# Adding the transposed adjacency on TensorE instead of GpSimd in a two-layer graph network

### What does this kernel compute?

```python
def _L0_gnn_ref(x, W, U, w_scale):
    Ws = 0.5 * (W + jnp.swapaxes(W, -1, -2))
    A = jax.nn.sigmoid(U @ U.T)
    K = Ws * A[None, :, :]
    deg = jnp.maximum(K.sum(axis=-1), EPS)
    d = jax.lax.rsqrt(deg)
    K = K * d[:, :, None] * d[:, None, :]
    return w_scale * jnp.einsum('bnm,bmc->bnc', K, x)

def _L1_gnn_ref(inp, adj, W, a):
    h = jnp.einsum('bnf,fo->bno', inp, W)
    lh = jax.nn.leaky_relu(h, negative_slope=ALPHA)
    e = (lh @ a[:F_OUT, 0])[:, :, None] + (lh @ a[F_OUT:, 0])[:, None, :]
    dj = M_MIX * adj + (1.0 - M_MIX) * e
    attention = jax.nn.softmax(jnp.where(dj > 0, dj, NEG_INF), axis=1)
    return jax.nn.relu(jnp.einsum('bij,bjo->bio', attention, h))

h = jnp.maximum(_layernorm(x, axis=-1), 0.0)
x = x + _L0_gnn_ref(h, adj, L0_gnn_U, L0_gnn_w_scale)
h = jnp.maximum(_layernorm(x, axis=-1), 0.0)
x = x + _L1_gnn_ref(h, adj, L1_gnn_W, L1_gnn_a)
```

### What does the change do?

The additions leave GpSimd. For every piece of at most four blocks (512 columns, 40 pieces a batch) TensorE multiplies the identity with the tile of W and then with the tile of W^T into one PSUM bank, and VectorE gates the piece out of PSUM into `k_rows`. The two banks for this were used by the gates at the start, which now have only the other two. Six rows (0 to 5) are made a batch ahead, at j = 10 to 15; rows 6 to 15 are made with the rows of layer 0. The leaky ReLU, an instruction of VectorE in place, is now the function of ScalarE's copy out of PSUM.

```diff
+K_IN = {4: 6, 6: 7} | {r: r for r in range(UNIT, TILES)}
+AHEAD_AT = {10: 0, 11: 1, 12: 2, 13: 3, 14: 4, 15: 5}
+EARLY, LATE = slice(0, 2), slice(2, None)
...
 def gpsimd
-            def sum_unit(b, n):
...
-                nc.gpsimd.tensor_tensor(k_rows[:, at:at + w], p[:, 0:w], p[:, w:2 * w], ALU.add).then_inc(s_sum, 1)
...
 def vector
-            def k_unit(b, n):
...
+            def make_k(b, r, some=slice(None)):
+                for n, c0, c1 in pieces_of(r, some):
...
+                    dve.wait_ge(s_sum, PIECE_AT[-1] * b + n + 1)
...
+                    nc.vector.tensor_tensor_reduce(k_rows[:, K_AT[r] + at:K_AT[r] + at + w], sum_bank(n)[:, 0:w],
+                                                   gate[:, GATE_AT[r] + at:GATE_AT[r] + at + w],
+                                                   0.5, 0.0, ALU.mult, ALU.add,
+                                                   deg_part[:, col:col + 1]).then_inc(s_k, 1)
...
             def step(b, l0, more):
+                    if rows and rows[0] in K_IN:
+                        make_k(b + 1, K_IN[rows[0]])
+                    if more and j in AHEAD_AT:
+                        make_k(b + 2, AHEAD_AT[j], EARLY)
                     logits(b, j)
...
-                    if l0 and j == TILES - 1:
-                        leaky(b + 1)
...
+                    if more and j in AHEAD_AT:
+                        make_k(b + 2, AHEAD_AT[j], LATE)
...
-                if more:
-                    make_k(b + 2, [0])
...
-                if more:
-                    make_k(b + 2, [1])
...
 def scalar
-                                         ACT.Copy).then_inc(s_drained, 1)
+                                         ACT.Prelu, alpha=SLOPE).then_inc(s_drained, 1)
...
 def tensor
+            def sum_row(b, r, some=slice(None)):
+                for n, c0, c1 in pieces_of(r, some):
...
+                    pe.wait_ge(s_pair[u % PAIR_SLOTS], 16 * (len(UNITS) // PAIR_SLOTS * b + u // PAIR_SLOTS + 1))
+                    if PIECE_AT[-1] * b + n >= 2:
+                        pe.wait_ge(s_k, PIECE_AT[-1] * b + n - 1)
...
+                    pe.matmul(sum_bank(n)[:, 0:w], ident, p[:, a:a + w], start=True, stop=False)
+                    pe.matmul(sum_bank(n)[:, 0:w], ident, p[:, whole + a:whole + a + w], start=False,
+                              stop=True).then_inc(s_sum, 1)
...
             def step(b, l0, more):
                     for r in rows[1:]:
+                        if r in K_IN:
+                            sum_row(b + 1, K_IN[r])
                         row(b + 1, r)
+                    if more and j in AHEAD_AT:
+                        sum_row(b + 2, AHEAD_AT[j], LATE)
...
+                    if l0 and ROWS_AT.get(j + 1, [0])[0] in K_IN:
+                        sum_row(b + 1, K_IN[ROWS_AT[j + 1][0]])
+                    if more and j + 1 in AHEAD_AT:
+                        sum_row(b + 2, AHEAD_AT[j + 1], EARLY)
```

More of the change, by code:

```diff
@@ L30 @@
 TINY = 1e-12
+SLOPE = 0.2
 STEEP = 2.0 ** 100
@@ L73 @@
 W_STEP = W_OUT + 2
-GATE_TURNS_BY = np.cumsum([-(-(TILES - r) // 4) for r in range(TILES)]).tolist()
-W_GATES = sum(-(-(TILES - r) // 4) for r in range(TILES))
+PIECES = [-(-(TILES - r) // 4) for r in range(TILES)]
+PIECE_AT = np.cumsum([0] + PIECES).tolist()
+W_GATES = PIECE_AT[-1]
 assert W_GATES % 2 == 0 and W_STEP % 2 == 0
@@ L82 @@
            8: [15, 16], 9: [17]}
[L83 to L90, removed]
+K_IN = {4: 6, 6: 7} | {r: r for r in range(UNIT, TILES)}
+AHEAD_AT = {10: 0, 11: 1, 12: 2, 13: 3, 14: 4, 15: 5}
+AHEAD_ROWS = len(AHEAD_AT)
+EARLY, LATE = slice(0, 2), slice(2, None)
+assert sorted([*AHEAD_AT.values(), *K_IN.values()]) == list(range(TILES)) and W_GATES % 2 == 0
 J_AGG, J_X1, J_CENTER, J_NORM, J_TURN, J_NEXT = 10, 11, 12, 13, 14, 14
@@ L145, in gnn_program @@
         acc1 = ctx.enter_context(nc.psum_tensor("acc1", [P, 2 * CHUNK], F32))
-        exps = ctx.enter_context(nc.psum_tensor("exps", [P, 2 * CHUNK], F32))
+        sums = ctx.enter_context(nc.psum_tensor("sums", [P, 2 * CHUNK], F32))
         work = ctx.enter_context(nc.psum_tensor("work", [P, 2 * CHUNK], F32))
@@ L178, in gnn_program @@
         s_norm = sem("ln_normed")
-        s_leaky = sem("leaky_made")
         s_begun = sem("logits_begun")
@@ L202, in bank, with sum_bank, pieces_of, sums_by @@
             return work[:, (n % 2) * CHUNK:(n % 2 + 1) * CHUNK]
-        def gate_bank(k):
-            two = work if k % 4 < 2 else exps
-            return two[:, (k % 2) * CHUNK:(k % 2 + 1) * CHUNK]
+        def sum_bank(n):
+            return sums[:, (n % 2) * CHUNK:(n % 2 + 1) * CHUNK]
+        def pieces_of(r, some=slice(None)):
+            return [(PIECE_AT[r] + k, r + 4 * k, min(r + 4 * k + 4, TILES)) for k in range(PIECES[r])[some]]
+        def sums_by(b, n):
+            r, _, c1 = UNITS[n]
+            return PIECE_AT[-1] * b + PIECE_AT[r] + -(-(c1 - r) // 4)
         def tch(ap):
@@ L234, in load_pairs_behind @@
                     if n + PAIR_SLOTS < len(UNITS):
-                        sp.wait_ge(s_sum, len(UNITS) * b + n + 1)
+                        sp.wait_ge(s_sum, sums_by(b, n))
                         load_pair(b, n + PAIR_SLOTS)
                     elif not last:
-                        sp.wait_ge(s_sum, len(UNITS) * b + n + 1)
+                        sp.wait_ge(s_sum, sums_by(b, n))
                         load_pair(b + 1, n + PAIR_SLOTS - len(UNITS))
@@ L259, in step @@
                     if l0:
-                        load_pairs_behind(b + 1, [n for r in ROWS_AT.get(j, []) for n in SUM_IN.get(r, [])], not more)
+                        for r in ROWS_AT.get(j, []):
+                            if r in K_IN:
+                                load_pairs_behind(b + 1, UNITS_OF[K_IN[r]], not more)
                     if j >= 2:
                         load_adjt_behind(b, j - 2, not l0)
-                    if more:
-                        load_pairs_behind(b + 2, SUMS_AHEAD_AT.get(j, []), False)
+                    if more and j in AHEAD_AT:
+                        load_pairs_behind(b + 2, UNITS_OF[AHEAD_AT[j]], False)
                     if j == J_CENTER and more:
@@ L288, in _ @@
                 load_adjt(0, j)
+            load_pairs_behind(1, UNITS_OF[1], False)
             sp.wait_ge(s_x1, 1)
             load_x(1)
-            load_pairs_behind(1, range(len(UNITS_OF[0]), AHEAD), False)
+            for r in range(2, AHEAD_ROWS):
+                load_pairs_behind(1, UNITS_OF[r], False)
             for b in range(BATCH - 2):
@@ L300, in _ @@
         def _(pool):
-            def sum_unit(b, n):
[L303 to L319, removed]
-                nc.gpsimd.tensor_tensor(k_rows[:, at:at + w], p[:, 0:w], p[:, w:2 * w], ALU.add).then_inc(s_sum, 1)
-            def sum_row(b, r):
-                for n in UNITS_OF[r]:
-                    sum_unit(b, n)
             def invert_degree(b, r):
@@ L330, in invert_degree, with row @@
                                         ALU.pow).then_inc(s_deg, 1)
-            def row(b, r, units):
+            def row(b, r):
                 if r >= 2:
                     invert_degree(b, r - 2)
-                for n in units:
-                    sum_unit(b, n)
             def add_layer0(b):
@@ L393, in step @@
                         for r in ROWS_AT.get(j, []):
-                            row(b + 1, r, SUM_IN.get(r, []))
+                            row(b + 1, r)
                     if j == 2:
@@ L403, in step @@
                             normalize(2 * (b + 1) + 1)
-                    if more:
-                        for n in SUMS_AHEAD_AT.get(j, []):
-                            sum_unit(b + 2, n)
                 if more:
@@ L421, in _ @@
             center(0, x_in[:, :])
-            sum_row(0, 0)
             normalize(0)
-            sum_row(0, 1)
-            sum_row(0, 2)
             for r in range(2, TILES + 2):
-                if r + 1 < UNIT:
-                    sum_row(0, r + 1)
-                row(0, r, UNITS_OF[r + 1] if r + 1 in range(UNIT, TILES) else [])
+                row(0, r)
             pool.wait_ge(s_cst, 16)
-            sum_row(1, 0)
             add_layer0(0)
             center(1, x1_next)
-            sum_row(1, 1)
             normalize(1)
-            sum_row(1, 2)
-            sum_row(1, 3)
             pool.wait_ge(s_filled, work_base(0) + W_XN + 2)
             center(2, x_in[:, :])
-            sum_row(1, 4)
             normalize(2)
-            sum_unit(1, AHEAD - 1)
             for b in range(BATCH - 2):
@@ L450, in _ @@
         def _(dve):
-            def k_unit(b, n):
[L453 to L463, removed]
+            def make_k(b, r, some=slice(None)):
+                for n, c0, c1 in pieces_of(r, some):
+                    if c0 == r and r >= UNIT:
+                        if r == UNIT:
+                            dve.wait_ge(s_filled, work_base(b) + TURN_AT[UNIT])
+                        dve.wait_ge(s_mm0, TILES * b + r - UNIT + 1)
```

(99 more changed lines are left out.)

6 lines of the change are left out of this document (removed).

### What did one profiled run look like?

How to read it: one execution, slowest core, us unless ns; L and a number is a source line. 1 busy time by engine, 2 the same in 40 slices (tenths; PEclk the granted TensorE clock), 3 DMA queues, 4 the chain that set the end, 5 groups by cost and what they waited for, 6 DMA issues and landing times.

```text
span 1209.8 us, 12437 instructions
## 1 busy us (share of the span) xinstructions
PE 855.8 (71%) x3888; PEld 363.7 (30%) x3888; DVE 841.3 (70%) x1386; ACT 836.1 (69%) x1418; POOL 873.7 (72%) x454
## 2 busy tenths in 40 slices
PE   7793589665894759855896649946697568967564
PEld 3341234222341324312342314413242133423111
DVE  3632685689748886598857897488875889474562
ACT  5352468864787659964798648876589547995894
POOL 5967887789967898598868899678876878632202
PEclk9897689877997979978998879969899779986877
DMA  5766467666777766775677666777577746442561
GB/s 215 278 229 276 163 222 295 245 251 228 255 273 288 265 234 239 282 280 197 236 274 295 239 227 247 285 267 277 218 277 262 265 178 239 167 173 105 226 244 52
DMA packets 48625, 286.29 MB, mean 237 GB/s; under 512 B 5408, under 2 KB 7584, under 8 KB 21920
## 3 DMA queue, kind: packets, MB, share of 16 engines
q1 hardware_dynamic: 48560, 285.50, 63.5%
HBM read 281.28 MB, written 4.19 MB: 236 GB/s over the span
## 4 chain that ended last, share of the span: by engine, by line
POOL 26%; PE 24%; ACT 18%; DVE 17%; issue 7%; DMA 6%; POOLq 0%; SPq 0%; ACTq 0%; DVEq 0%
POOL k_rows L320 9%; PE acc L935 8%; PE acc L860 7%; DVE adjt L499 6%; POOL deg_inv L329 6%; ACT adjt L714 6%; PE work L839 6%; ACT adjt L722 5%; ACT left L631 4%; POOL ln_var L358 4%; DMA x_in<-x_rows 3%; DMA pair<-adj_pairs 2%; DVE k_rows L460 2%; DVE shift L517 2%; POOL x_norm L360 2%
## 5 line engine op out<-in xcount | busy, mean ns | idle before, releaser
L320 POOL TENSOR_TENSOR k_rows<-pair 128x1024 f32<-128x1024 f32 (+1 forms) x192 | 402.4, 2106 | 27.4 <-PE work L839 25.1
L499 DVE CUSTOM_DVE_ANT_0 adjt<-adjt,src_row 128x2048 f32<-128x2048 f32 x128 | 370.8, 2897 | 46.6 <-ACT src_row L695 31.4
L935 PE MATMUL acc<-adjt,weighed 128*64 128x512 f32 x1024 | 294.5, 705 | 108.3 <-ACT weighed L732 107.0
L329 POOL TENSOR_TENSOR deg_inv<-deg,minus_half 128x1 f32<-128x1 f32 x128 | 203.5, 1592 | 99.1 <-DVE deg L474 99.0
L714 ACT ACTIVATE adjt<-adjt,edge 128x2048 f32<-128x2048 f32 x128 | 255.5, 1996 | 27.7 <-DVE edge L510 23.0
L722 ACT ACTIVATE adjt<-adjt,shift 128x2048 f32<-128x2048 f32 x128 | 255.5, 1996 | 0.1
L460 DVE CUSTOM_DVE_ANT_0 k_rows<-k_rows,gate 128x1024 f32<-128x1024 f32 (+1 forms) x192 | 215.9, 1162 | 52.5 <-POOL k_rows L320 52.5
L860 PE MATMUL acc<-k_rows,scaled 128*64 128x512 f32 (+3 forms) x640 | 185.5, 589 | 68.9 <-ACT scaled L641 68.9
L860 PE MATMUL acc<-left,scaled 128*64 128x512 f32 (+3 forms) x576 | 158.7, 539 | 28.7 <-ACT scaled L641 28.5
L631 ACT ACTIVATE left<-work 128x512 f32<-128x512 f32 (+3 forms) x288 | 148.4, 521 | 34.8 <-PE work L839 34.7
L839 PE MATMUL work<-cst,k_rows 128*128 128x128 f32 x960 | 147.4, 285 | 14.2 <-ACT left L631 7.1
(11 more groups left out here) (66 smaller groups left out, 837.8 us busy)
## 6 DMA issues: line engine op xcount, KB each, us to landing
adjt<-adj_t SPq DMA_DIRECT2D x128, 1024.0 KB, 5.7
pair<-adj_pairs SPq DMA_DIRECT2D x80, 1024.0 KB, 5.3
pair<-adj_pairs SPq DMA_DIRECT2D x16, 896.0 KB, 4.4
pair<-adj_pairs SPq DMA_DIRECT2D x16, 768.0 KB, 6.3
pair<-adj_pairs SPq DMA_DIRECT2D x16, 640.0 KB, 4.0
pair<-adj_pairs SPq DMA_DIRECT2D x16, 512.0 KB, 3.6
pair<-adj_pairs SPq DMA_DIRECT2D x16, 384.0 KB, 3.2
x_in<-x_rows SPq DMA_DIRECT2D x8, 512.0 KB, 5.1
```

The lines of the kernel that those rows point to most:

```text
L320: nc.gpsimd.tensor_tensor(k_rows[:, at:at + w], p[:, 0:w], p[:, w:2 * w], ALU.add).then_inc(s_sum, 1)
L329: nc.gpsimd.tensor_tensor(deg_inv[:, r:r + 1], deg[:, r:r + 1], minus_half[:, r:r + 1], ALU.pow).then_inc(s_deg, 1)
L499: nc.vector.tensor_tensor_reduce(a, a, src_row[:, :], -0.8, 3.0e38, ALU.add, ALU.min, low[:, j:j + 1]).then_inc(s_t, 1)
L935: m = pe.matmul(chunk_of(acc1, q), weighed[j % 2][:, :], adjt[j % ADJT_SLOTS][:, q * CHUNK:(q + 1) * CHUNK], start=(j == 0), stop=False)
```

### How long did it take before?

| | before |
|---|---|
| time, median of 3 runs | 1217.27 us (1211.90 to 1221.96) |
| the profiled execution, its time | 1211.67 us |
| its span | 1209.8 us |
| TensorE busy (matmul) | 855.8 us, 71% |
| VectorE busy | 841.3 us, 70% |
| ScalarE busy | 836.1 us, 69% |
| GpSimd busy | 873.7 us, 72% |
| granted TensorE clock, mean | 0.866 |
| chain that ended last: GpSimd / TensorE / ScalarE / VectorE | 26% / 24% / 18% / 17% |

### What did the forecast say?

TensorE bounds j = 1 to 9, VectorE and ScalarE lead at j = 10 to 15, a chain through VectorE, GpSimd and a load ends the step. 1217 + 168 + 20 + 45 = 1450 us, range 1370 to 1520.

### What happened to the run time?

The kernel now needs 21.4% more time.

The changed kernel takes 1478.20 us (median of 4 runs, 1477.50 to 1478.68) against 1217.72 us before: ratio 1.214, 95% interval 1.209 to 1.219. It is slower by about 260 us. The profiled execution took 1478.09 us with a span of 1476.3 us.

What follows compares the result with a forecast made beforehand.

Steps and rivals of the forecast that it cites:

- six steps of +28 us: Six steps that also make rows ahead: net +28 us each, 168 us in the sum.
- the seventh with what follows +20: Seventh step, which makes no rows ahead: about +20 us.
- the start +45: Before the first step: 38 us of sums between the gates and another 38 us after, some +45 us.
- The price of a product, 0.95 us: Identity product of 512 columns on TensorE, priced from the gate products: 1.05 us each, about 0.95 us at full clock.
- +26 us in the full stage: At j = 1 to 9, TensorE already full: rows 6 to 15, 55 blocks, add 26 us.
- +16 us at j = 10 to 15, and 14 us less at a step's end: Rows 0 to 5: 38 us against some 20 us free, +16 us; GpSimd sums, load, gate pairs, leaky ReLU go, 14 us.
- the 8.9 us that were to go: At the step's end: GpSimd's sums and the load between them, 8.9 us, would leave the chain.
- The strongest way to the other side: Identity product at half price, GpSimd's waits go: near 1205 us; chances: faster by over 1% 0.04, within 1% 0.03.
- 32 us a batch fit into idle TensorE time: At half price, a batch's products, 32 us, fit TensorE's idle part, some 45 us in a step of 140 us.

### Why was the prediction right, and which of its terms were off?

The main cause of the slowdown is TensorE's own time for the identity products, 0.86 us for 512 columns at full clock, of which two fifths (55 of 136 blocks) land where TensorE had almost nothing free and the others where its free time took them up only in part. Three measurements carry that. The same products added to the old kernel as idle work, reading a tile that is there anyway and writing banks that nobody reads, made it 237 us slower (1213.9 to 1450.8 us). With the second product of each piece left out and every bank, wait and order kept, the changed kernel fell from 1478.2 to 1327.2 us; with no addition at all it took 1165.8 us: 161 us for the first product, with the hand-over through PSUM that comes with it, and 151 us for the second alone. And leaving out the second product in rows 6 to 15 alone saved 84.8 us: about 10.5 us a step came off (170.9 to 160.3), and the third step's stage of j = 1 to 9 (from its first gather of layer 1 to its last layer-0 product, the full stage below) got 10.9 us shorter. The changed kernel took 27 us more than the old one with idle products, although its GpSimd is relieved: 10 us at the start and 3.1 us in each of six steps. This remainder was not taken apart; in the third step the changed kernel's chain runs three times from a sum through VectorE's gate to the logits behind it (at 675.07, 683.98 and 703.51 us), which makes the hand-over a likely part of it, not a shown one.

- **Forecast 1450 us, measured 1478.2.** Its terms were six steps of +28 us (measured 29.8, from 141.1 to 170.9), the seventh with what follows +20 (17.1), and the start +45 (70.6). The mechanism, a TensorE that has no room for the products, was right, and the start is the term that was mis-sized. That the step came within 2 us is in part luck: its two halves were off by -5.9 and +8.6 us (below), and the two errors nearly cancel.
- **The price of a product, 0.95 us: the busy time of the old kernel's gate products, 29.5 us for 28, times a clock of about 0.9.** It is 0.86 us, and the clock does not explain the difference: over the gate products (7.30 to 38.60 us) the granted clock on record is 1.00. The old kernel's records of them in order of time (start us, us, what):

```profile
7.42 3.78 PE L981 MATMUL work<-src_row 128*128 128x512 f32 x4 [7.42 <-DMA src_row<-u_t]
11.00 2.27 PE L981 MATMUL exps<-src_row 128*128 128x512 f32 x4
13.11 1.88 PE L981 MATMUL work<-src_row 128*128 128x512 f32 x4
14.82 1.67 PE L981 MATMUL exps<-src_row 128*128 128x512 f32 x4
```

  Four records are two products. From start to start the first two, after 7.42 us of idle time, took 3.58 us; the pair at 13.11 us took 1.71, 0.86 us each, as the identity products do. The 29.5 us hold the slow first pair and count twice the time in which one group of records still runs and the next has begun. With 0.86 us a batch is 58 us of TensorE, not 65. That the identity product would be priced like a 128-wide float32 product, and not like the 64-wide gathers that run in pairs (four of 512 columns in 1.94 us), was right. The Trainium skill, in "TensorE: Matmul & The Clock Gate", section "Step-by-step: what each phase is for", says that throughput is one column per cycle; an estimate by its 2.4 GHz is 0.21 us for 512 columns. The trace of these float32 products shows 0.86 us, four times that, and the measurement decides.
- **"+26 us in the full stage".** The mechanism held: TensorE was busy 59.47 of 63.93 us there and is now busy 83.45 of 84.06. Its work grew by 24.0 us, less than 26 by the price, and the 4.5 us that had been free took a part: +20.1 us.
- **"+16 us at j = 10 to 15, and 14 us less at a step's end".** Together +2 was forecast and +10.6 measured, from the end of the full stage to the next step's first gather; idle products in the old kernel alone made this part 7.9 us longer (76.0 to 83.9). TensorE's work there grew by 31.5 us only, though the products of rows 0 to 5 are 35 us at 0.86 us: its other work got shorter as the granted clock went from 0.78 to 0.95 (the products into `acc` from 25.84 to 21.63 us). Cut at VectorE's first instruction that writes `edge` (552.78 us in the old kernel, 719.51 us in the changed one), the part ahead of it went from 49.8 to 66.4 us (+16.6, with one gate pair and the leaky ReLU already off it), the part behind it, up to the next step's first product, from 22.2 to 15.8 us (-6.5). The step that failed here is the 8.9 us that were to go with two sums on GpSimd and the load between them. They stand in the chain of the old kernel, but beside and behind the next step's first product, not ahead of it. That product, from TensorE's records in order of time (start us, us, what, in brackets the idle time before it):

```profile
575.02 3.59 PE L860 MATMUL acc<-k_rows,scaled 128*64 128x512 f32 x8 [9.72 <-ACT scaled L641]
```

  The two sums ran from 574.53 to 575.50 us and from 580.46 to 583.48 us, the load between them. They lay beside TensorE's products in the full stage, where work nearly as long ran anyway, so taking them away could not shorten the step's end. With no addition on any engine the full stage fell by 2.4 us (63.9 to 61.5) and the whole step by 7 us only (141.1 to 134.0).

  What the end did gain can be read off the chain. The old kernel:

```profile
552.78 1.79 DVE edge L505
...
556.73 1.14 DVE k_rows L460
557.88 1.25 DVE k_rows L460
559.14 1.14 DVE ln_var L488
560.30 1.35 DVE ln_var L490
561.72 4.90 POOL ln_var L358
566.69 2.40 POOL x_norm L360
569.09 2.88 POOL left L382
571.97 2.57 POOL deg_inv L329
```

  and the same stretch of the changed kernel:

```profile
719.51 1.93 DVE edge L470
...
723.58 1.14 DVE ln_var L453
724.74 0.19 DVE ln_var L455
...
725.00 4.98 POOL ln_var L339
730.05 1.90 POOL x_norm L341
731.95 2.30 POOL left L363
734.25 0.53 POOL deg_inv L312
...
735.26 3.68 PE acc L837 x8
```

  A gate pair of VectorE (2.4 us) is gone, and what VectorE and GpSimd no longer do side by side got shorter: 1.35 to 0.19, 2.57 to 0.53, and about half a microsecond each for the two wide GpSimd instructions between them (`x_norm`, 2.40 to 1.90, and `left`, 2.88 to 2.30).

- **"The start, some +45 us".** It was 70.6. The estimate counted the products of rows 0 to 5 of the first two batches, twice 38 us, and left out those of rows 6 to 15 of the first batch, 26 us by its own price, which also run before the first step. The changed kernel's trace has 248 records of identity products ahead of its first gather, those of all 62 pieces: 93 us at 0.86 us for 512 columns. The idle products alone made the start 60.4 us longer (156.0 to 216.4). The other 10 us were not taken apart; two waits stand on the changed kernel's chain. The gates now also wait for the constants that hold the identity (first gate at 14.60 us, at 7.42 us in the old kernel), and one load of adjacency is waited for in TensorE's order. From the changed kernel's chain:

```profile
4.82 9.64 DMA cst<-consts
14.60 3.40 PE work L964 x4
...
163.88 13.91 DMA pair<-adj_pairs
```

- **The strongest way to the other side: at half the price it would end near 1205 us.** The price was not half, and the time given for that case was wrong too. With half the product work, the kernel took 1327.2 us, 9% slower than before. "32 us a batch fit into idle TensorE time", taken as some 45 us in a step (the old kernel's third step had 39.6), compares sums over a step; in the full stage, where 55 of the 136 blocks land, 4.5 us were free, and one product a piece brought 12 us of work there, which made the stage 8.6 us longer (63.9 to 72.5).
- **Freeing GpSimd.** It was 72% busy and held the largest share of the chain (26%), but without any addition at all the kernel was only 48 us faster than before (1165.8 against 1213.9 us), while the leaky ReLU in ScalarE's copy, put alone into the old kernel, already gave 9 us (ratio 0.992, interval 0.990 to 0.995). TensorE's own work bounds the full stage whoever adds: without any addition it was busy 59.6 of that stage's 61.5 us. Outside it the loads of the adjacency come next on the chain (16.7, 9.4 and 9.1 us in single waits).

### What carries over to other kernels?

Moving work to another engine is priced by the stage in which it lands: take that engine's free time stage by stage, since 40 us free in a step of 140 were worth little when 4.5 of them lay where two fifths of the work went. A price is read from start to start in order of time, not from busy times of groups added up: here 0.86 us against 1.05. A row of the chain that ended last names work that something waited for, but not the gain from removing it: see first whether the next product on the limiting engine really starts after it. What a relief can bring at most can be had in one run, by leaving the work out altogether; here it was 48 us, with the change's other edits in it, where the additions on TensorE cost 161 us with one product a piece and 312 us with two.

### What did the runs show of the hardware that was not expected?

Some of VectorE's instructions took far longer while GpSimd added. The logits of layer 1 on VectorE, in the kernel before:

```profile
L499 DVE CUSTOM_DVE_ANT_0 adjt<-adjt,src_row 128x2048 f32<-128x2048 f32 x128 | 370.8, 2897 | 46.6 <-ACT src_row L695 31.4 <-DMA adjt<-adj_t 14.3 <-issue 0.2
L517 DVE TENSOR_TENSOR shift<-low,edge 128x1 f32<-128x1 f32 x128 | 86.1, 672 | 3.0
```

and in the changed kernel:

```profile
L464 DVE CUSTOM_DVE_ANT_0 adjt<-adjt,src_row 128x2048 f32<-128x2048 f32 x128 | 302.1, 2361 | 22.0 <-DMA adjt<-adj_t 12.7
L482 DVE TENSOR_TENSOR shift<-low,edge 128x1 f32<-128x1 f32 x128 | 25.1, 196 | 3.0
```

The mean fell from 2897 to 2361 ns, and that of a subtraction of one column from 672 to 196 ns. Not every one was slower: the medians are the same in both kernels (2293 and 2292 ns, 160 and 159 ns). But 61 of the 128 logits instructions took more than 2.4 us in the old kernel, the longest 4.2, and on average GpSimd worked beside these for 97% of their time, beside the others for 52%; in the changed kernel 8 of 128 took that long. In the old kernel with idle products, where GpSimd still adds, they took 2792 and 560 ns. The Trainium skill, in "SBUF — State Buffer", section "Who interferes with whom", says that a VectorE instruction with two inputs in SBUF contends with a GpSimd instruction that reads SBUF; both of these instructions read two tiles in SBUF, and the trace agrees in direction. What VectorE's 199 us less were worth was not measured by itself; TensorE had become the limit, with 70% of the chain that ended last.
